# Range checks of a chunked GRU: sums of squares by ScalarE in place of maxima by VectorE

**Profiler page.** One profiled execution on the slowest core, in us unless ns is written; L12 is line 12 of the kernel. 1 busy time (PEld: TensorE's weight loads), 2 busy tenths in 40 slices (PEclk: granted clock), 3 DMA queues, 4 the chain that ended last, 5 costly groups with the idle time before them and its releaser, 6 DMA issues.

```text
span 235.6 us, 13427 instructions; the slowest of 8 cores (230.0 to 235.6 us)
## 1 busy us (share of the span) xinstructions
PE 216.7 (92%) x6025; PEld 205.4 (87%) x6025; DVE 175.4 (74%) x420; ACT 149.6 (64%) x383; POOL 31.9 (14%) x47
## 2 busy tenths in 40 slices
PE   2489999999999999999999999999999999898993
PEld 0258888899988999999999999999999999898992
DVE  0466779738777787776667859999679997789975
ACT  3167285678878778795787557566466665475651
POOL 0010020002422223330000000000120333033210
PEclk9999999999999999999999999999999999999999
DMA  6999989400000000000000000000000000200010
GB/s 134 279 335 294 300 226 108 77 1 6 3 6 3 6 4 3 6 4 6 3 6 3 7 3 6 3 6 3 7 3 7 3 6 3 97 3 3 6 72 25
DMA packets 2793, 12.20 MB, mean 52 GB/s; under 512 B 560, under 2 KB 688, under 8 KB 1968
## 3 DMA queue, kind: packets, MB, share of 16 engines
q1 hardware_dynamic: 2016, 9.56, 12.7%
q0 software_dynamic: 576, 1.77, 5.3%
q10 hardware_dynamic: 144, 0.01, 0.0%
HBM read 12.04 MB, written 1.06 MB: 56 GB/s over the span
## 4 chain that ended last, share of the span: by engine, by line
PE 74%; DVE 10%; ACT 6%; DMA 4%; issue 4%; SPq 0%; DVEq 0%
PE own_bank L909 29%; PE past_bank L909 25%; PE spare L909 5%; PE own_bank L1021 5%; PE own_bank L1024 5%; PE own_bank L1027 5%; DMA ring<-w_in 4%; DVE peaks L653 2%; DVE h_hi L687 1%; DVE taken L679 1%; DVE rh_hi L663 1%; DVE past_kept L749 1%; ACT past_bank L442 1%; ACT cand L428 1%; ACT own_bank L473 1%
## 5 line engine op out<-in xcount | busy, mean ns | idle before, releaser
L909 PE MATMUL own_bank<-h_hi,w_store 128*128 128x65 f16 x1312 | 48.8, 193 | 2.3 <-DVE h_hi L687 1.5
L909 PE MATMUL past_bank<-past_x,w_store 128*128 128x64 f16 (+1 forms) x1248 | 49.1, 194 | 0.1
L909 PEld LDWEIGHTS own_bank<-h_hi,w_store 128*128 128x128 f16 x1312 | 43.6, 97 | 3.4 <-issue 3.2
L909 PEld LDWEIGHTS past_bank<-past_x,w_store 128*128 128x128 f16 x1248 | 42.2, 98 | 0.2 <-issue 0.2
L909 PE MATMUL past_bank<-past_h,w_store 128*128 128x64 f16 x896 | 34.8, 194 | 0.8 <-DVE past_h L611 0.4
L473 ACT ACTIVATE own_bank<-x_sums 128x260 f32<-128x260 f32 x84 | 32.5, 392 | 2.9 <-DVE x_sums L605 0.9
L909 PEld LDWEIGHTS past_bank<-past_h,w_store 128*128 128x128 f16 x896 | 30.0, 98 | 1.0 <-issue 1.0
L909 PE MATMUL own_bank<-rh_hi,w_store 128*128 128x65 f16 x720 | 26.8, 193 | 2.2 <-issue 1.2
L909 PEld LDWEIGHTS own_bank<-rh_hi,w_store 128*128 128x128 f16 x720 | 23.9, 97 | 2.8 <-issue 2.8
L1021 PE MATMUL own_bank<-x_parts,w_store 128*128 128x272 f16 x96 | 16.4, 298 | 7.0 <-DVE x_parts L632 6.3
L442 ACT ACTIVATE past_bank<-past_bias_seed 128x256 f32<-128x256 f32 x53 | 20.5, 387 | 1.7
(11 more groups left out here) (103 smaller groups left out, 354.4 us busy)
## 6 DMA issues: line engine op xcount, KB each, us to landing
ring<-w_in SPq DMA_DIRECT2D x6, 1024.0 KB, 15.4
past_x<-x_past_in POOLq DMA_DIRECT2D x4, 432.0 KB, 9.0
x_own<-x_own_in SPq DMA_DIRECT2D x2, 544.0 KB, 8.9
ring<-w_in SPq DMA_DIRECT2D x1, 768.0 KB, 10.0
out<-y SPq DMA_DIRECT2D x1, 520.0 KB, 3.6
out<-y SPq DMA_DIRECT2D x1, 390.0 KB, 2.5
ring<-w_in SPq DMA_DIRECT2D x1, 256.0 KB, 3.5
out<-y SPq DMA_DIRECT2D x1, 130.0 KB, 1.7
```

Source lines behind the costliest of these rows:

```text
L909: return nc.tensor.matmul(dst, weights, v, start=False, stop=True, skip_group_check=True)
```

**Old kernel.**

- Time before, median of 3 runs: 237.77 us (236.09 to 237.94)
- The profiled execution's own time: 237.37 us
- Its span (slowest of 8 cores): 235.6 us (the cores: 230.0 to 235.6)
- TensorE matmul (PE) busy: 216.7 us, 92%
- VectorE (DVE) busy: 175.4 us, 74%
- ScalarE (ACT) busy: 149.6 us, 64%
- GpSimd (POOL) busy: 31.9 us, 14%
- Granted TensorE clock: full speed in every slice of the span

**Reference program.**

```python
x = x + gru(x, h0)          # x: (2, 2048, 512), h0: (2, 512), hidden size 512
# gru, for t in 0..2047, with comb = [x_t, h]:
z = sigmoid(comb @ Wz + bz)
r = sigmoid(comb @ Wr + br)
h_cand = tanh([x_t, r * h] @ Wh + bh)
h_new = (1 - z) * h + z * h_cand                      # this is y_t
h = tanh(h_new @ Wp + bp) if (t + 1) % 4 == 0 and t < 2047 else h_new
```

**Modification.** The 14 pieces of the weights (1,024 columns each) and the two of own input (1,088 columns each) are no longer reduced to a maximum by VectorE. ScalarE squares each and sums the squares into one column, in 16 slots: ahead of the candidate in each of the steps 19 to 28, and in steps 20, 24 and 28 also behind the activations of the pass (ahead of r_gate) and behind the candidate (ahead of past_r). Past's four pieces stay maxima by VectorE, now in steps 21, 22, 25 and 26 between `keep_state` and `new_state`. Nothing is put at the end of a step. The bounds are those of sums of squares.

```diff
-PEAKS = W_PIECES + OWN_PIECES + PAST_PIECES + 1
-WAITING_PEAKS = list(range(GATES_FULL_FROM, LAST))
-CLOSING_PEAKS = [n for n in range(GATES_FULL_FROM, LAST - 1) if n % PROP != PROP - 1]
+X_LEAST_SUM, W_LEAST_SUM = X_LEAST ** 2 * KT * OWN_LEN // OWN_PARTS * OWN_BLOCKS, W_LEAST ** 2 * KT * DIM // 2
+PEAKS = PAST_PIECES + 1
+SQUARES = OWN_PIECES + W_PIECES
+AFTER_PASS, AHEAD_OF_CANDIDATE, AFTER_CANDIDATE = range(3)
+SQUARE_SLOTS = [(n, slot) for n in range(GATES_FULL_FROM, LAST - 2) for slot in range(3) if n % PROP == 0 or slot == AHEAD_OF_CANDIDATE]
+PAST_PEAKS = [21, 22, 25, 26]
+JUNK_SLOT = 3
...
+        junk = ring[:, JUNK_SLOT, :]
...
+            def square(n, slot):
+                if (n, slot) not in SQUARE_SLOTS:
+                    return
+                i = SQUARE_SLOTS.index((n, slot))
+                if i < OWN_PIECES:
+                    src = x_hi[:, i].rearrange("p k t c -> p (k t c)")
+                else:
+                    b, half = divmod(i - OWN_PIECES, 2)
+                    src = w_hi[:, b, half * HALF:(half + 1) * HALF].rearrange("p m k n -> p (m k n)")
+                if i:
+                    act.wait_ge(squared, i)
+                nc.scalar.activation(junk[:, 0:src.shape[1]], src, ACT.Square, accum_out=squares[:, i:i + 1]).then_inc(squared, 1)
...
                     past_gate(C, past_cand, ACT.Tanh, n - 1)
+                    square(n, AFTER_PASS)
                     gate(R, r_gate, ACT.Sigmoid, n)
...
+                    square(n, AHEAD_OF_CANDIDATE)
                     gate(C, cand, ACT.Tanh, n)
...
                 seed_next(n, C)
+                square(n, AFTER_CANDIDATE)
                 past_gate(R, past_r, ACT.Sigmoid, n)
...
+                dve.wait_ge(squared, SQUARES)
+                nc.vector.tensor_scalar(checks[:, at + PEAKS:at + PEAKS + SQUARES], squares[:], PART_MOST ** 2, None, ALU.is_le).then_inc(ranges_checked, 1)
...
-                if n in WAITING_PEAKS:
-                    i = WAITING_PEAKS.index(n)
-                    peak(i)
+                if n in PAST_PEAKS:
+                    peak(PAST_PEAKS.index(n))
...
-                if n in CLOSING_PEAKS:
-                    peak(PEAKS - 2 - CLOSING_PEAKS.index(n))
```

More of the change, by code:

```diff
@@ L110 @@
 W_PIECES, PAST_PIECES, OWN_PIECES = 2 * W_BLOCKS, PAST_PARTS, OWN_PARTS
-PEAKS = W_PIECES + OWN_PIECES + PAST_PIECES + 1
-WAITING_PEAKS = list(range(GATES_FULL_FROM, LAST))
-CLOSING_PEAKS = [n for n in range(GATES_FULL_FROM, LAST - 1) if n % PROP != PROP - 1]
-assert len(WAITING_PEAKS + CLOSING_PEAKS) == PEAKS - 1
-LEASTS = W_PIECES + OWN_PIECES
+PEAKS = PAST_PIECES + 1
+SQUARES = OWN_PIECES + W_PIECES
+AFTER_PASS, AHEAD_OF_CANDIDATE, AFTER_CANDIDATE = range(3)
+SQUARE_SLOTS = [(n, slot) for n in range(GATES_FULL_FROM, LAST - 2) for slot in range(3) if n % PROP == 0 or slot == AHEAD_OF_CANDIDATE]
+assert len(SQUARE_SLOTS) == SQUARES
+PAST_PEAKS = [21, 22, 25, 26]
+JUNK_SLOT = 3
+LEASTS = SQUARES
 OWN_SEAMS = OWN - 1
 GAPS = KT * (OWN_SEAMS + PASTS)
-CHECKS = GAPS + PEAKS + LEASTS
+CHECKS = GAPS + PEAKS + SQUARES + LEASTS
 def gru_kernel(nc, x_own_in, x_past_in, x_seq_in, w_in, vecs_in, marks_in, out):
@@ L176, in gru_kernel @@
         y_part = sb("y_part", [P, KT, OWN])
-        peaks = sb("peaks", [P, PEAKS])
+        peaks, squares = sb("peaks", [P, PEAKS]), sb("squares", [P, SQUARES])
+        junk = ring[:, JUNK_SLOT, :]
         checks = sb("checks", [P, CHECKS], F16)
@@ L230, in gru_kernel @@
         y_part_ready, y_ready, y_stored = sem("y_part_ready"), sem("y_ready"), sem("y_stored")
+        squared = sem("squared")
         most_ready, ranges_checked = sem("most_ready"), sem("ranges_checked")
@@ L525, in _ @@
                 seed_first(g)
+            act.wait_ge(w_lo_ready, lows_to(JUNK_SLOT))
             for n in range(START + 1, STEPS):
@@ L638, in split_x @@
                 nc.vector.scalar_tensor_tensor(x_lo[:, part, ks], x_own[:, part, ks], X_SCALE, x_hi[:, part, ks], ALU.mult, ALU.subtract).then_inc(x_lo_ready, 1)
[L640 to L649, removed]
             def peak(i):
-                src, axes = piece(i)
-                nc.vector.tensor_reduce(peaks[:, i:i + 1], src, axes, ALU.max, apply_absolute_value=True).then_inc(peak_ready, 1)
+                dve.wait_ge(past_loaded[i], 16)
+                src = past_x[:, i * PAST_FOLD:(i + 1) * PAST_FOLD, :, 0:PAST_BLOCKS]
+                nc.vector.tensor_reduce(peaks[:, i:i + 1], src, AX.XYZ, ALU.max, apply_absolute_value=True).then_inc(peak_ready, 1)
             def state_at(n):
@@ L728, in check_ranges @@
                 nc.vector.tensor_scalar(checks[:, at:at + PEAKS], peaks[:], PART_MOST, None, ALU.is_le).then_inc(ranges_checked, 1)
+                dve.wait_ge(squared, SQUARES)
+                nc.vector.tensor_scalar(checks[:, at + PEAKS:at + PEAKS + SQUARES], squares[:], PART_MOST ** 2, None, ALU.is_le).then_inc(ranges_checked, 1)
                 dve.wait_ge(n_reached_ready, 1)
-                nc.vector.tensor_scalar(checks[:, at + PEAKS:CHECKS], n_reached, 1.0, None, ALU.is_ge).then_inc(ranges_checked, 1)
-                dve.wait_ge(ranges_checked, 2)
+                nc.vector.tensor_scalar(checks[:, at + PEAKS + SQUARES:CHECKS], n_reached, 1.0, None, ALU.is_ge).then_inc(ranges_checked, 1)
+                dve.wait_ge(ranges_checked, 3)
                 with nc.allow_low_precision("counts under 2048"):
@@ L834, in _ @@
                     past_keep(n)
-                if n in CLOSING_PEAKS:
-                    peak(PEAKS - 2 - CLOSING_PEAKS.index(n))
                 if n == LAST - 1:
-                    dve.wait_ge(peak_ready, PEAKS)
-                    nc.vector.tensor_scalar(reached[:, 0:OWN_PIECES], peaks[:, 0:OWN_PIECES], X_LEAST, None, ALU.is_ge).then_inc(reached_ready, 1)
-                    nc.vector.tensor_scalar(reached[:, OWN_PIECES:LEASTS], peaks[:, OWN_PIECES:LEASTS], W_LEAST, None, ALU.is_ge).then_inc(reached_ready, 1)
+                    dve.wait_ge(squared, SQUARES)
+                    nc.vector.tensor_scalar(reached[:, 0:OWN_PIECES], squares[:, 0:OWN_PIECES], X_LEAST_SUM, None, ALU.is_ge).then_inc(reached_ready, 1)
+                    nc.vector.tensor_scalar(reached[:, OWN_PIECES:LEASTS], squares[:, OWN_PIECES:LEASTS], W_LEAST_SUM, None, ALU.is_ge).then_inc(reached_ready, 1)
             past_new_state(LAST)
```

**Outcome.** Change in run time: -0.38%.

The kernel after takes 236.30 us (median of 20 runs, 235.02 to 238.65) where the kernel before takes 237.21 us (median of 20 runs, 235.64 to 238.39). The ratio is 0.9962, with a 95% interval of 0.9943 to 0.998: about 0.9 us faster. The profiled execution has a span of 233.5 us on its slowest core.

A forecast was written before the change was run, and what follows sets the result against it. TensorE was taken to bound the kernel from 130 to 228 us. The terms 1.6 - 0.7 - 0.1 = 0.8 us less, off 237.8, gave 237.0 us, with 8 chances in 10 for 235.2 to 238.6.

The forecast's parts named there:

- TensorE is the bound: From 130 to 228 us TensorE has almost no gap; VectorE and ScalarE matter only where a product waits for them.
- 1.6 us are won: Gain from taking sixteen maxima off VectorE: about 1.5 us of TensorE waits and some 0.1 us around the pass.
- all three waits for h_hi: TensorE's three waits for VectorE's new state between 130 and 228 us, 1.5 us together, all expected to go.
- 0.1 us around the pass: Some 0.1 us less from the waits around the pass, on top of about 1.5 us.
- A maximum between kept and taken is what delays h_hi: A 1.21 us maximum between keep_state and taken outlasts cand; the next step's first product comes 0.75 us late at 215.42.
- A square takes 1.1 us: Each of sixteen squares on ScalarE, taken from a scaled copy of 1,088 columns at 1.10 us; about 18 us in all.
- The squares cost 0.7 us: New TensorE idle time from squares delaying cand by a few tenths, mostly hidden: 0.5 us in step 28, 0.2 elsewhere.
- 0.5 of it in step 28: Step 28 holds three squares and thin cover, so 0.5 us of new TensorE idle was allowed there.
- The thin cover of step 28: Claim that step 28, with three squares, has little cover for a delay; 0.5 us of new TensorE idle allowed.
- The added compare costs 0.1 us: The compare added at the end costs about 0.2 us, half of it hidden; 0.1 us in the sum.
- The way to the other side: Accumulator reads (1.4 us in all) or table loads delay r_gate and cand in ten steps: 3 us lost, 239.2 us; no chance given.

**Why the prediction was right.**

The prediction said 237.0 us from 237.8, a gain of 0.8 us as 1.6 won less 0.7 and 0.1 lost. Measured were 236.30 us against 237.21 us, a ratio of 0.9962 (0.9943 to 0.998), a gain of 0.91 us. In the stage that holds the checks, from the pass of step 19 to the pass of step 31, the cores with the fewest pauses took 93.29 us before and 92.36 us after, 0.93 us less. That the sum came out so near is in part luck: some of its terms were too large and others too small, as told below.

In the names of the trace, cand is the activated candidate; VectorE makes taken from it, adds kept, and so gets h_hi, the high part of the new state; rh_hi is the high part of r times h, which the candidate's products need. The main cause is that TensorE, which bounds this stage, no longer waits for a new state that VectorE's maxima made late. With the squares left out as well, so that only past's four maxima remained, the stage took 91.61 us: taking sixteen maxima off VectorE and moving past's four from the ends of steps is worth 1.68 us. The sixteen squares on ScalarE gave 0.75 us of it back (92.36 - 91.61).

- *TensorE is the bound, and VectorE's and ScalarE's work counts only where a product waits for it.* Right. VectorE was relieved of 16.9 busy us and ScalarE loaded with 15.9, and the time moved by 0.9 us.
- *1.6 us are won, all three waits for h_hi going and 0.1 us around the pass.* The sum was right (1.68 us), its parts were not. With the squares left out, the three waits ahead of steps 26, 30 and 31 were shorter than before by 0.18, 0.61 and 0.25 us, 1.04 us in all instead of 1.5. With no maximum near it, the chain from cand over taken to h_hi still leaves TensorE 0.3 us idle ahead of steps 30 and 31; ahead of step 26 the 1.77 us maximum of past's input, which the change puts into step 25, ends 0.27 us after cand in the kernel without squares and leaves the same 0.3 us. The rest of the 1.68 us came from 0.39 us at the pass of step 23, where a maximum had made h_hi late and the prediction had allowed 0.1 us around the pass, and from small pieces of about 0.1 us or less.
- *A maximum between kept and taken is what delays h_hi, and one at the end of a step makes it worse by delaying rh_hi.* Right in direction, but neither of the two delays much by itself. With only the eight maxima at the end of steps left out of the kernel before, the stage took 92.03 us (with a TensorE pause of 0.25 us in it); with only the twelve between kept and taken left out, 91.68 us. Each alone gives most of the 1.68 us, so the cost is in the pair: the first makes rh_hi late, which by itself costs little, but then the second begins late and ends after cand is ready (0.7 us after it ahead of step 30, and 0.2 us with the first one gone).
- *A square takes 1.1 us.* Right: 1.04 us for 1,024 columns, plus a read of the accumulator of 0.19 us that overlaps its neighbours, so that cand begins 1.03 us after the square's start. By the Trainium skill, page ScalarE: Activation LUTs, section What ACT_TABLE_LOAD costs, an ACTIVATE with immediate scale and bias takes 186 ns and 0.833 ns a column. The estimate from it for 1,024 columns is 1,039 ns, and the trace agrees with 1,043 ns.
- *The squares cost 0.7 us, 0.5 of it in step 28 and 0.2 elsewhere.* The sum was right (0.75 us); the place was not. Step 28's three squares cost 0.19 us, as much as step 20's, both through past_h, which stands behind cand on ScalarE. The passes of steps 23 and 27 lost 0.16 and 0.10 us through h_hi, and the rest is small pieces. Three squares in a step are not what costs: with the six behind the pass and behind the candidate alone the stage took 91.93 us, and its last third, with step 28, was no longer than with none (29.51 us as against 29.52); with the ten ahead of the candidate alone that third took 29.71 us, as with all sixteen (29.72). The thin cover of step 28 was real, but TensorE waited there before the change too, 0.4 us in its trace.
- *The added compare costs 0.1 us.* Not seen, and the wrong term: it takes 0.17 us of VectorE in step 31, and VectorE still waits 0.66 us for cand behind it, so nothing is delayed.
- *The way to the other side, reads of the accumulator and table loads.* The reads came (16 of 0.19 us) but overlapped; a table load did not. The only one is that at the start, 1,283 ns. The Trainium skill states about 1,283 ns for the load itself (ScalarE: Activation LUTs, What ACT_TABLE_LOAD costs), and the trace agrees.

How near the edge the squares stand shows with each done twice: the stage took 105.62 us, 13.3 us longer. The first square in a slot cost 0.05 us on average, the second 0.83 us.

What stays open: the whole times do not bear out the sizes that the stage gives. The kernel without squares took 0.9975 of before (0.9945 to 1.0005), and if the squares cost 0.75 us it should be 0.993, just outside. With squares or maxima left out in the other ways, save the squares done twice, the whole time gained 0.2 to 0.4% where the stage's gain is 0.4 to 0.7% of it, within the intervals but each time less. The causes and the places are read from the stage, in one execution of each kernel. Nor was a kernel without any maximum run.

**What to carry to other kernels.**

Work that is off the critical path is priced by the gap it stands in, and gaps in a row share one budget: here two maxima in succession, one ahead of rh_hi and one ahead of taken, cost what neither cost alone, so before moving work to another engine, try to leave out or move one of each pair. In an engine's idle time ahead of a result that others wait for, the part of the work that fits is nearly free (0.05 us for the first square in a slot) and the rest is mostly paid (0.83 us for the second, of 1.03). Where a wait in the trace is said to be caused by an instruction, take off only what the chain behind it would not cost by itself; a gap does not go to zero when its named cause does (0.3 us stayed ahead of steps 30 and 31).

**What the runs showed of the hardware that was not expected.**

A sum over an ACTIVATE adds an instruction of its own, ACTIVATION_READ_ACCUMULATOR, with 188 ns in the trace. What was not expected is that it overlaps both neighbours: it begins 0.94 us into the square of 1.04 us, and cand begins 0.09 us after it, so ScalarE loses about 0.1 us or less.

TensorE pauses that the trace calls issue came on some cores and not on others, at differing places, in every kernel here: within the stage 0.3 to 0.8 us on five of eight cores before, none on three; 0.2 to 1.4 us on four of eight after. They are as large as the change, and the slowest cores before and after had some of them (0.8 and 1.0 us), which is why single spans did not show it. Not all are listed: the 0.25 us in one group of products, with only the maxima at the end of steps left out, are in no list of waits.
